# Frames loaded as whole rows, values' products in 32x32 tiles, and a fourth unit slot in an audio tower

### What is the reference?

```python
x = x[:, :368].reshape(128, 23, 1024)              # 16 frames of 64 features make a token
h = ln(ln(x) * g1 + b1) @ W + b  ->  ln(...) * g2 + b2            # W: 1024 x 512
q, k, v = ln(h) @ Wq + bq, ln(h) @ Wk + bk, ln(h) @ Wv + bv       # 16 heads, 4 groups of keys, 32 wide
h = h + softmax(rope(q) rope(k)^T / sqrt(32) + causal) v @ Wo + bo
soft = sigmoid(pweight) - sigmoid(nweight)         # 512 x 512 x 4 bits each
h = h + ln(h) @ (einsum(soft, exps * sigmoid(mask)) * scale)^T + bias
```

### Which lines change?

The frames come as three DMAs of whole rows (4 KB each), one for each tile; tile 0's and parts of W go on the ACT queue, tiles 1 and 2 and the other parts of W on the SP queue. The turns take two blocks of tiles 1 and 0 at a time, and the late tile's turns come in two steps of four blocks at the end. The values are no longer spread to a block diagonal: each 32x32 block is multiplied by itself, with the values as the stationary side, into two joined PSUM banks, so that the heads come out with features on the partitions, without VectorE's turn. Their low part moves from GpSimd to VectorE. The units have four slots. PSUM banks are dealt out anew, Wo's rows are loaded by head in four DMAs, and the order of work is changed on every engine.

```diff
-UNIT_SLOTS = 3
+UNIT_SLOTS = 4
-        unit_stage = sb("unit_stage", [P, 2 * UNIT])
+        unit_stage = sb("unit_stage", [P, 4 * UNIT])
-        slots = [unit_stage[:], w_stage[:, KH * HID:], row_stage[:, 0:2 * UNIT]]
+        slots = [unit_stage[:, 0:2 * UNIT], unit_stage[:, 2 * UNIT:], w_stage[:, KH * HID:], row_stage[:, 0:2 * UNIT]]
...
+        pv_bank, wo_bank = [turn_pair, acc_pair], [acc[0], s_bank[0], s_bank[1]]
...
         @block.sync
-            def load_frames(i, j):
+            def load_frames(j):
                 t, m = TILES[j]
-                cols = slice(i * X_GROUP * P, (i + 1) * X_GROUP * P)
-                sp.dma_start(x_rows[0:m, j, cols], x_rows_in[t:t + m, cols]).then_inc(x_here[i], 16)
+                sp.dma_start(x_rows[0:m, j, :], x_rows_in[t:t + m]).then_inc(x_here[j], 16)
...
-                sp.dma_start(wo_raw, Wo.rearrange("(k p) n -> p k n", p=P)).then_inc(wo_here, 16)
+                for g in range(GROUPS):
+                    sp.dma_start(wo_raw[quadrant(g)], Wo[g * P:(g + 1) * P].rearrange("(e d) n -> d e n", d=HEAD)).then_inc(wo_here, 16)
...
-            load_frames(0, 1)
-            load_row_vectors()
             load_gates()
             load_columns()
-            load_frames(0, 0)
-            load_frames(0, 2)
-            load_frames(1, 1)
+            load_row_vectors()
+            load_frames(1)
+            load_w(0)
+            load_w(2)
+            load_frames(2)
             load_tables()
-            load_frames(1, 0)
...
-            load_frames(3, 2)
             load_b()
             load_wqkv(0)
-            load_wqkv(1)
             load_unit(0)
             load_unit(1)
+            load_wqkv(1)
             load_wqkv(2)
-            load_wo()
             load_qkv_bias()
             load_unit(2)
+            load_wo()
             load_unit(3)
...
         @block.tensor
-            def x_turn(k):
+            def x_turn(n):
                 pe.wait_ge(ident_set, 1)
-                pe.wait_ge(x_here[k // X_GROUP], 16 * NT)
-                if k >= X_BANKS:
-                    pe.wait_ge(x_lo_s, k - X_BANKS + 1)
-                elif k == X_BANKS - 1:
+                if n >= X_BANKS:
+                    pe.wait_ge(x_lo_s[0], X_PAIR * (n - X_BANKS + 1))
+                elif n == X_BANKS - 1:
                     pe.wait_ge(rows_spread, len(ROWS))
-                for j, (t, m) in enumerate(TILES):
-                    mm = nc.tensor.transpose(x_bank[k % X_BANKS][:, t:t + m], x_rows[0:m, j, k * P:(k + 1) * P], ident[0:m, 0:m])
+                bank, pairs = x_bank[n % X_BANKS], KX // X_PAIR
+                blocks = range(n * X_PAIR, (n + 1) * X_PAIR) if n < pairs else range((n - pairs) * X_FOUR, (n - pairs + 1) * X_FOUR)
+                for j in (1, 0) if n < pairs else (NT - 1,):
+                    t, m = TILES[j]
+                    pe.wait_ge(x_here[j], 16)
+                    for i, k in enumerate(blocks):
+                        at = i * X_AT + t - LATE_TOK if n < pairs else i * P
+                        mm = nc.tensor.transpose(bank[:, at:at + m], x_rows[0:m, j, k * P:(k + 1) * P], ident[0:m, 0:m])
                 mm.then_inc(x_turned, 1)
...
+            def value_products(c, i):
+                for s in range(i, CHUNK, 2):
+                    rows = quadrant(s)
+                    for g in range(GROUPS):
+                        mm = nc.tensor.matmul(pv_bank[c % 2][quadrant(g), s * X_AT:s * X_AT + P], values_sb[rows, c, g * HEAD:(g + 1) * HEAD],
+                                              probT[rows, c % 2, g * PER:(g + 1) * PER, :].rearrange("p a q -> p (a q)"), start=True, stop=True)
+                return mm
             def values(c):
                 pe.wait_ge(p_turned, c + 1)
                 pe.wait_ge(v_out, c // 2 + 1)
                 if c == 0:
                     pe.wait_ge(a_out, BLOCKS)
+                elif c == 1:
+                    pe.wait_ge(b_out, BLOCKS)
                 else:
-                    pe.wait_ge(o_turned, c)
-                for g in range(GROUPS):
-                    mm = nc.tensor.matmul(o_bank[:, g * P:(g + 1) * P], probT[:, c % 2, g * PER:(g + 1) * PER, :].rearrange("p a q -> p (a q)"),
-                                          v_diag[:, c, g, :, :].rearrange("p a d -> p (a d)"), start=True, stop=True)
-                mm.then_inc(pv_acc, 1)
+                    pe.wait_ge(oT_lo_s, c - 1)
+                value_products(c, 0).then_inc(pv_half, 1)
+                pe.wait_ge(pv_half, c + 1)
+                value_products(c, 1).then_inc(pv_acc, 1)
...
@@ order of the token product on TensorE
             x_turn(0)
             x_turn(1)
+            x_turn(2)
             spread_f_bias()
-            x_turn(2)
-            x_product(2, 0)
+            x_product(0, 0)
             x_product(1, 0)
...
+            y_fold(0)
+            fold_turn(1)
+            x_product(1, 7)
+            x_product(2, 0)
+            y_fold(1)
             x_product(2, 1)
...
         @block.scalar
             def spread_values(r):
                 act.wait_ge(v_acc, r + 1)
-                act.wait_ge(zeroed, ZEROED_VALUES)
-                for s in range(CHUNK):
-                    rows = quadrant(s)
-                    ins = nc.scalar.activation(v_diag[rows, 2 * r:2 * r + 2, :, s, :].rearrange("p c g d -> p (c g) d"),
-                                               v_bank[r][rows, 0:2 * P].rearrange("p (a d) -> p a d", d=Q), ACT.Copy)
-                ins.then_inc(v_out, 1)
+                nc.scalar.activation(values_sb[:, 2 * r:2 * r + 2, :].rearrange("p c d -> p (c d)"), v_bank[r][:, 0:2 * P], ACT.Copy).then_inc(v_out, 1)
...
-            load_w(0)
+            load_frames(0)
             load_w(1)
-            extra_high()
-            load_w(2)
-            gate_tanhs()
-            w_high(0)
             load_w(3)
             load_w(4)
...
+            fold_out(0)
+            sums_out()
             wqkv_high(0)
-            sums_out()
-            fold_out(0)
-            wqkv_high(1)
+            spread_mask()
+            fold_out(1)
             unit_tanhs(0, 0)
             unit_tanhs(0, 1)
-            fold_out(1)
             unit_tanhs(1, 0)
             unit_tanhs(1, 1)
+            wqkv_high(1)
...
         @block.vector
-            def turn_heads(c):
-                dve.wait_ge(pv_acc, c + 1)
-                if c >= 2:
-                    dve.wait_ge(oT_lo_s, c - 1)
-                nc.vector.transpose(oT[:, c % 2].rearrange("p g s q -> p (g s q)"), o_bank[:]).then_inc(o_turned, 1)
+            def o_low(c):
+                dve.wait_ge(oT_hi_s, c + 1)
+                nc.vector.tensor_tensor(heads_of(oT_lo, c), turned_heads(c), heads_of(oT_hi, c).bitcast(F32), ALU.subtract).then_inc(oT_lo_s, 1)
```

More of the change, by code:

```diff
@@ L71 @@
 W_GROUPS = [(0, 1), (1, 1), (2, 2), (4, 2), (6, 2)]
-X_GROUP, X_BANKS = 2, 3
+X_BANKS = 3
+X_PAIR, X_FOUR, X_AT = 2, 4, 2 * P
+X_TURNS = KX // X_PAIR + KX // X_FOUR
 WQKV_PIECES = BLOCKS // 2
@@ L183, in audio_tower @@
             "columns_here", "gates_here", "b_here", "rows_here", "qkv_bias_here", "tables_here", "wo_here", "out_stored"))
-        (extra_hi_s, extra_lo_s, x_hi_s, x_lo_s, w_hi_s, y_acc) = map(sem, (
-            "extra_hi_s", "extra_lo_s", "x_hi_s", "x_lo_s", "w_hi_s", "y_acc"))
+        (extra_hi_s, extra_lo_s, w_hi_s, y_acc) = map(sem, ("extra_hi_s", "extra_lo_s", "w_hi_s", "y_acc"))
+        x_hi_s, x_lo_s = ([sem(f"{n}_early"), sem(f"{n}_late")] for n in ("x_hi", "x_lo"))
         w_lo_s = {False: sem("w_lo_dve"), True: sem("w_lo_pool")}
@@ L209, in audio_tower, with x_early, x_late @@
         unit_tanh, unit_acc, gate_sums_s, wf_lo_s = sem("unit_tanh"), sem("unit_acc"), sem("gate_sums_s"), sem("wf_lo_s")
+        def x_early(k):
+            return slice(LATE_TOK, TOK), x_bank[k // X_PAIR % X_BANKS][:, k % X_PAIR * X_AT:k % X_PAIR * X_AT + A_TOK]
+        def x_late(k):
+            n = KX // X_PAIR + k // X_FOUR
+            return slice(0, LATE_TOK), x_bank[n % X_BANKS][:, k % X_FOUR * P:k % X_FOUR * P + LATE_TOK]
         def group_of(k):
@@ L626, in _ @@
             x_product(2, 4)
-            fold_turn(1)
             x_product(2, 5)
@@ L639, in _ @@
             project(3)
+            project(4)
             h_turn(2)
-            project(4)
+            project(5)
             project_late(0)
@@ L658, in _ @@
             unit_product(4)
+            unit_product(5)
             values(1)
-            unit_product(5)
             values(2)
             wo_tile(0)
+            wo_tile(1)
             values(3)
-            wo_tile(1)
+            unit_product(6)
+            unit_product(7)
             wo_tile(2)
             f_turn(0)
-            unit_product(6)
-            unit_product(7)
+            f_turn(1)
             f_tile(0)
-            f_turn(1)
             f_turn(2)
@@ L688, in x_high, with x_high_late @@
                 act.wait_ge(columns_here, 16)
-                act.wait_ge(x_turned, k + 1)
```

(157 more changed lines are left out.)

147 lines of the change are left out of this document (71 added, 76 removed).

### Where does the old version spend its time?

The page is one execution under the profiler, slowest core; times in us unless marked ns, Lnnn a source line. Parts: engine busy times, 40 slices in busy tenths (PEclk is TensorE's granted clock), DMA queues, the critical chain, the costliest instruction groups (busy, mean ns, idle before and its releaser), DMA issues.

```text
span 100.7 us, 1877 instructions; the slowest of 8 cores (96.6 to 100.7 us)
## 1 busy us (share of the span) xinstructions
PE 88.9 (88%) x646; PEld 64.2 (64%) x646; DVE 61.5 (61%) x146; ACT 58.2 (58%) x101; POOL 45.1 (45%) x59
## 2 busy tenths in 40 slices
PE   6996989149999999999999999998979999999940
PEld 3432567047886446637999996875568876577930
DVE  0008941907395189867499797987894946807410
ACT  3107803624394930959799999997969438282000
POOL 7900040805059532393961824777636052097000
PEclk9997559995899999999999999999999999999999
DMA  2767895599711989933991000599490000000341
GB/s 25 149 189 162 196 330 207 167 299 279 257 36 35 294 287 369 360 119 97 339 357 55 0 0 0 96 355 356 118 336 4 0 0 10 0 0 0 113 136 50
DMA packets 14215, 15.56 MB, mean 155 GB/s; under 512 B 985, under 2 KB 12415, under 8 KB 14206
## 3 DMA queue, kind: packets, MB, share of 16 engines
q1 hardware_dynamic: 13102, 13.35, 42.6%
q10 hardware_dynamic: 1104, 2.10, 8.3%
HBM read 14.69 MB, written 0.75 MB: 153 GB/s over the span
## 4 chain that ended last, share of the span: by engine, by line
PE 68%; DMA 14%; issue 7%; ACT 5%; SPq 2%; DVE 0%; ACTq 0%
PE acc L365 18%; PE acc L368 9%; PE s_bank L365 8%; DMA row_stage<-in_ffn_units 8%; DMA row_stage<-in_x_rows 7%; PE acc L470 5%; PE unit_bank L582 5%; PE s_bank L368 4%; PE acc L427 2%; PE o_bank L519 2%; ACT w_stage L724 2%; PE o_bank L365 2%; PE s_bank L590 2%; PE unit_bank L398 1%; PE o_bank L398 1%
## 5 line engine op out<-in xcount | busy, mean ns | idle before, releaser
L365 PE MATMUL acc<-weights,acts 128*115 128x512 f32 (+4 forms) x80 | 24.8, 417 | 0.0
L365 PEld LDWEIGHTS acc<-weights,acts 128*115 128x115 f32 (+3 forms) x80 | 14.9, 201 | 4.9 <-issue 1.9
L368 PE MATMUL acc<-weights,acts 128*115 128x512 f32 (+4 forms) x40 | 14.3, 406 | 0.0
L935 POOL TENSOR_TENSOR weights<-w_stage,weights 128x512 fp32r<-128x512 f32 x4 | 5.1, 1276 | 18.5 <-ACT weights L694 18.5
L956 POOL TENSOR_TENSOR qkv<-qkv,cos_all 128x506 f32<-128x506 f32 (+3 forms) x5 | 5.9, 1172 | 6.7 <-DVE swapped L1156 6.7
L368 PEld LDWEIGHTS acc<-weights,acts 128*115 128x115 f32 (+3 forms) x40 | 7.6, 195 | 1.9
L1109 DVE TENSOR_TENSOR weights<-w_stage,weights 128x512 fp32r<-128x512 f32 (+1 forms) x6 | 5.2, 859 | 5.2 <-ACT weights L694 5.2
L946 POOL TENSOR_TENSOR wqkv_lo<-wqkv_stage,wqkv_hi 128x1024 fp32r<-128x1024 f32 x3 | 7.4, 2454 | 1.7 <-ACT wqkv_hi L718 1.7
L694 ACT ACTIVATE weights<-w_stage 128x512 fp32r<-128x512 f32 x8 | 4.7, 620 | 4.3 <-DMA w_stage<-in_W 4.3
L724 ACT ACTIVATE w_stage<-w_stage 128x1024 f32<-128x1024 f32 x6 | 6.1, 1049 | 0.0
L724 ACT ACTIVATE unit_stage<-unit_stage 128x1024 f32<-128x1024 f32 x6 | 6.1, 1048 | 0.0
(11 more groups left out here) (176 smaller groups left out, 203.5 us busy)
## 6 DMA issues: line engine op xcount, KB each, us to landing
unit_stage<-in_ffn_units SPq DMA_DIRECT2D x3, 1024.0 KB, 9.6
w_stage<-in_ffn_units SPq DMA_DIRECT2D x3, 1024.0 KB, 7.5
row_stage<-in_ffn_units SPq DMA_DIRECT2D x2, 1024.0 KB, 10.2
w_stage<-in_W ACTq DMA_DIRECT2D x3, 512.0 KB, 10.7
wqkv_stage<-in_Wqkv SPq DMA_DIRECT2D x3, 512.0 KB, 9.0
w_stage<-in_Wo SPq DMA_DIRECT2D x1, 1024.0 KB, 12.7
w_stage<-in_W ACTq DMA_DIRECT2D x2, 256.0 KB, 5.5
row_stage<-in_x_rows SPq DMA_DIRECT2D x4, 128.0 KB
```

Of the source, the lines that this page charges most:

```text
L365: nc.tensor.matmul(bank, lhs, rhs, start=first and n == 0, stop=False)
L368: return nc.tensor.matmul(bank, lhs, rhs, start=False, stop=last)
L935: nc.gpsimd.tensor_tensor(w_lo[:, k, :], w_raw[:, k, :], w_hi[:, k, :].bitcast(F32), ALU.subtract).then_inc(w_lo_s[True], 1)
```

### What were the times without the change?

| what | value |
|---|---|
| time, median of 3 runs (lowest to highest) | 101.24 us (100.56 to 102.09) |
| profiled execution: its time, its span on the slowest core | 102.49 us, 100.7 us |
| spans of the eight cores | 96.6 to 100.7 us |
| TensorE busy (matmul), weight loads | 88.9 us (88%), 64.2 us |
| VectorE, ScalarE, GpSimd busy | 61.5, 58.2, 45.1 us |
| moved by DMA | 15.56 MB, 12,415 of 14,215 packets under 2 KB |
| chain that ended last | PE 68%, DMA 14%, issue 7%, ACT 5% |

### What was expected?

TensorE was busy for 88.9 of 100.7 us, so only its waits or half clock could be won there. 101.24 - 3 - 1.5 - 1.5 = 95.2, with some given back 96.0 us, range 92.5 to 99.8.

### What happened to the run time?

Slower: a run takes 3.7% more time than it did.

| | before | after |
|---|---|---|
| time, median of 5 runs each | 101.28 us | 105.13 us |
| ratio after to before, 95% interval | | 1.037 (1.032 to 1.043) |
| profiled execution's span, slowest core | 100.7 us | 104.2 us |
| cores' spans | 96.6 to 100.7 us | 99.8 to 104.2 us |
| TensorE busy, share of span | 88.9 us, 88% | 90.5 us, 87% |

The account below looks back on a forecast made before the run.

Parts of the forecast that it names:

- The first turn about where it was: Start: first turn expected unmoved, though waiting for two whole tiles, 1.01 MB instead of 0.37 MB, in 4 KB rows.
- 3 us behind the first turn: Stretch behind the first turn: TensorE's 3.56 us wait and half clock shrink, tile 2's turns come last; gain 3 us.
- TensorE at half clock: Start: half clock from 10 to 15 us counted among what the 3 us gain behind the first turn could win.
- The last fold's wait: End of token product: fold waits behind two tanh calls, 2.02 us; its copy now goes ahead of them, gain 1.5 us.
- A fourth slot and whole copies give 1.5 us: Attention: unit 5's load waited for unit 2's slot, 7.70 us in the chain; fourth slot, two copies for eight, gain 1.5 us.
- The small products cost about the same: Values' products: four times as many small products cost about the same; two halves with a wait between bring 0 or 0.1 us each.
- The rival of the slower side: Start: frames share early microseconds with W, first turn slips 2 us to 11.6, longer half clock, 103.5 us; chance of slower 0.06.
- The two terms of 1.5 us behind the start: End of token product and attention: last fold's wait gone, 1.5 us; fourth slot and whole copies, 1.5 us.

### Why was the prediction wrong?

**Main cause.** The changed kernel (105.1 us against 101.3) loads tile 0's frames, 125 whole rows of 4 KB, as one DMA on the ACT queue. Its packets ran at most 6 or 7 at once, for 8 to 10 us, and the 6 KB of the row vectors, on the other queue, landed only as they ended. TensorE's list begins with the row vectors' products, so these started at 11.9 us instead of 5.9 and the first turn of frames at 17.3 instead of 9.3 (medians of eight cores). Cutting the 125 rows into 112 and 13 (and 115 into 112 and 3) and nothing else brought the row products to 6.6 us, the end of the token product from 44.5 to 39.1 us and the kernel from 1.037 to 0.992 (0.984 to 1.000) of the time before. It is the narrow load and its long packets together: with the 125 rows loaded in four pieces of 1 KB rows the load stayed as narrow (7 or 8 packets at once, until 10.8 to 15.5 us), but the row products started at 7.6 us and the kernel took 1.011 of the time before. The Trainium skill, page "DMA: Bandwidth & Descriptors", section "Why a DMA increments its semaphore by 16 and not by 1", says that a DMA runs on the largest number of engines up to 16 that divides its rows: by it 125 and 115 rows get 5, and 112 and 128 rows 16. The packets agree roughly: 6 or 7 at once with 125 rows, 14 or 15 with 112, 14 to 18 with 128. A sharper sign is the 24 KB of columns beside the 125 rows: on every core 88 of their 128 packets ran early and the other 40, 5 of 16, only by the time tile 0's last packets ran.

**"The first turn about where it was": the step that failed.** The prediction compared bytes, 1.01 MB instead of 0.37 MB, and set longer rows against them. Two things it missed, and a third it named only in its rival. The first is how a load spreads over the DMA engines: 125 rows of 4 KB kept a few of them busy up to 10 or 12 us, with no piece landing sooner. The second is the order of TensorE's list: the 6 KB at its head, not the frames, ended the wait (10.84 us in the chain). Their new place behind two other small loads is harmless by itself: given to the kernel before, it moved the row products from 5.9 to 6.3 us and the time not at all (1.004). The third is the clock behind the wait: at half clock the row products took 5.4 us instead of 2.8 to 3.3. The term was 0 and measured 8.0 us, 6.0 by the late row vectors and 2.0 by what came between them and the first turn.

**"3 us behind the first turn": right in kind, and too small.** From first turn to the end of the token product the new kernel takes 27.2 us instead of 31.9, 4.7 less. TensorE had stood idle for 1.1 to 4.1 us in that stretch (median 2.9), the 3.56 us of the slowest core among them, and now stands for less than 0.1 on every core. That is about 2.9 of the 4.7; where the rest comes from is not shown.

**"TensorE at half clock" as something to win: wrong.** The half clock grew, from 6.8 to 10.2 us a core to 10.2 to 13.7, and ended at 20.8 to 24.1 us. Four more warm-up products ended at 8.8 to 9.8 us, too early to reach the row products. They kept the clock at 0.95 from 8 to 12 us, it fell to 0.52 from 12 to 16, and the time stayed (1.039). Only the three cores with the shortest idle time left ended the token product some 2 us sooner, and they were not the slowest.

**The last fold's wait, 1.5 of 2.02 us: there was no such wait.** The 2.02 us of ScalarE in the chain of the kernel before ran beside TensorE's own products, which ended 0.06 us ahead of the fold, on all eight cores. After the change it is 0.06 again. The term was a stretch of the chain taken for idle time, and there was nothing to win.

**"A fourth slot and whole copies give 1.5 us": not found.** With everything behind the token product new and the start old, the kernel ran at 1.005 (0.995 to 1.015) of the time before. From the token product's end to the last addition it is 54.1 us in the changed kernel and 53.6 before. The 7.70 us of the load in the chain is gone, but TensorE had worked through it. Its idle time ahead of and among the values' products had been 1.3 us on the slowest core, so 1.5 was more than there was, and 2.6 us stand there now.

**"The small products cost about the same": right for their busy time, wrong for the path.** 128 records of 32x32 took 4.0 us, 32 of 128x128 had taken 4.5. But TensorE paused 0.5 to 2.1 us among them, on each of the eight cores at the same place, behind 78 of the 128 records, and on five of the eight the granted clock then fell to 0.5 (1.2 GHz) in the first Wo tile, 2.8 to 3.5 us for 8 records instead of 2.05. The pause was up to 3.0 us where the frames were issued ahead of the small loads and up to 3.8 us with 112 rows, though not on the cores that came there first: with 112 rows the core that ended the token product at 37.4 us paused 0.5 us, and one that ended it at 39.1 us paused 3.8. With 112 rows 5.3 us were won at the start and 4.3 at the end. The pause (median 1.3 us instead of 1.0) and the first Wo tile (3.5 instead of 2.9) make up most of that difference.

**The rival of the slower side** (first turn at 11.6 us from W sharing the queues, 103.5 us) had the right side and the wrong mechanism: holding back 1 MB of W left the row products at 11.3 us. It was given 0.06, too little for a start in which two other loads had moved ahead of the first thing TensorE waits for.

**With the start mended the forecast still does not come.** With 112 rows the token product ended 2.0 us sooner than in the kernel before and the last addition 0.5 us sooner. The two terms of 1.5 us behind the start were never there.

**Still open:** the packets say when they ran, not on which engine, so that the row vectors' packet stands on one of tile 0's engines is inferred from its time and from the columns' 88 and 40; why packets of 1 KB let it through sooner; and two cores of eight kept row products at 11.5 us with 1 KB rows, which nothing here explains.

### What carries over to other kernels?

Before costing a load by its bytes, look at how many rows it has and at the DMA share while it runs: 500 KB in 125 rows took 8 to 10 us, at a DMA share of 0.2 to 0.6 in the first four, and 112 rows plus 13 took 4 to 6 us. Find the first instruction of each engine's list and follow its own load, however small; here 6 KB set the start of a 100 us kernel. A stretch of another engine in the chain is not yet idle time: ask when the waiting engine's own work ended, here 0.06 us before a fold that the chain gave 2.02 us. And a stage that ends sooner is worth only what the next tight place lets through.

### What did the runs show of the hardware?

- The pause in the small products goes with TensorE's instructions. A 16 KB packet of the instruction queue landed shortly before each pause ended, and TensorE went on 1.3 to 1.5 us after it, in 19 of 19 pauses looked at (three kernels, pauses of 0.5 to 3.8 us). Examples:

```
kernel, core                 pause, us         16 KB packet lands    TensorE goes on after
after, 1                     73.11 to 73.59    72.19                 1.40
after, 3                     74.38 to 76.51    75.16                 1.35
112 rows, 3                  67.91 to 71.68    70.28                 1.40
frames ahead of small, 7     70.33 to 73.28    71.88                 1.40
```

  The pause is tied to a place in the list and not to the data: with four more warm-up products at its head, 8 matmul records, it came 8 records sooner on all eight cores, behind 70 of the 128 values' records instead of 78. The kernel before has a packet at about the same time (landed at 67.3 to 71.6 us over its eight cores) and no such pause. The Trainium skill, page "Runtime: NRT & Kernel Launch", section "Instruction fetch mechanics", says that instructions come in blocks of 16 KiB, 256 instructions each, and that crossing a block is mostly hidden. The packets have that size; that it is mostly hidden does not hold here, where the 32x32 products run through a matmul and a weight load in about 28 ns (16 of each in 0.45 us). That this pace is what uncovers the crossing is likely and not shown, and what makes the packet late is open.

- In the changed kernel pauses of 0.5, 1.0 and 1.3 us were followed by full clock in the next tile on three cores (2.05 to 2.07 us for 8 records), and pauses of 0.8 to 2.1 us by a lower one on five (2.8 to 3.5 us). The pause's length alone does not tell which.

- With the frames issued first 278 GB/s were moved in the second slice of the page, with the small loads first and tile 0 beside them 41, and with small loads first in the kernel before 55. In that last kernel it cost nothing, since the row products still started at 6.3 us.
